# Issuing the later loads after the first rows, with all engine programs in a new order, in a gated cross-attention block

## What was changed

SyncE waits for the rows of the first group (two DMAs of 16 each) where it waited for the first halves of Wq and Wk. The variance of groups 0 and 1 becomes one instruction over four sequences. The banks of several steps are others, and the lists of TensorE, ScalarE, VectorE and GpSimd are in a new order throughout. Both folds of B now stand ahead of group 1's t, the first scores stand after the first three-pass t product, and the first exponential after the sixth copy of t.

```diff
-        var_add = sb("var_add", [P, 1])
+        var_add = sb("var_add", [P, GB])
...
-        T0_BANKS = [bank[n] for n in (4, 5, 6, 7, 4, 1, 2, 3)]
+        T0_BANKS = [bank[n] for n in (4, 5, 6, 7, 4, 1, 2, 5)]
...
-        KVT_BANKS = [bank[n] for n in (2, 6, 7, 6)]
-        FOLD_B = [bank[n] for n in (5, 4, 7, 5)]
-        XT_BANKS = [bank[n] for n in (6, 0, 1, 5, 6)]
+        KVT_BANKS = [bank[n] for n in (2, 3, 7, 7)]
+        FOLD_B = [bank[n] for n in (6, 7, 4, 5)]
+        XT_BANKS = [bank[n] for n in (6, 0, 2, 0, 3)]
...
-            sp.wait_ge(wqk_in[0], 32)
+            sp.wait_ge(raw_in[0], 32)
             sp.dma_start(mask_u8[:, :, :].rearrange("p b f -> p (b f)"), mask).then_inc(mask_in, 16)
             sp.dma_start(raw[:, GB:2 * GB, :], kv_second).then_inc(raw_in[1], 16)
             sp.dma_start(row[:, :, :], rows).then_inc(rows_in, 16)
...
             pe.wait_ge(t0_out_act, 1)
             t_first(4)
+            pe.wait_ge(a_lo_done, 4)
+            scores(0, 0)
             pe.wait_ge(a_copied[1], 1)
-            pe.wait_ge(a_lo_done, 2)
             t_first(5)
             pe.wait_ge(kvT_out, 2)
+            pe.wait_ge(latT_hi_done, 1)
             t_first(6)
-            pe.wait_ge(a_lo_done, 3)
+            pe.wait_ge(t0_out_dve, 1)
             t_first(7)
+            kv_transposes(1)
             pe.wait_ge(t0_out_act, 2)
-            kv_transposes(1)
-            pe.wait_ge(a_lo_done, 4)
-            scores(0, 0)
+            pe.wait_ge(t0_out_dve, 2)
+            b_fold(0)
             pe.wait_ge(t0_out_act, 4)
             scores(0, 1)
-            pe.wait_ge(kvT_out, 4)
+            pe.wait_ge(t0_out_dve, 3)
+            b_fold(1)
+            scores(1, 0)
+            pe.wait_ge(b_lo_done, 1)
             t_beside(1, 0)
...
-                for b in range(GB):
-                    mm = dve.tensor_scalar(kv_w[:, g % 2, b:b + 1], kv_mv[:, g % 2, b, 1:2], var_mul[:, 0:1], var_add[:, 0:1],
-                                           ALU.mult, ALU.add)
-                mm.then_inc(ln_var, 1)
+                if g < 2:
+                    dve.scalar_tensor_tensor(kv_w[:, g, :], kv_mv[:, g, :, 1], var_mul[:, 0:1], var_add[:, :],
+                                             ALU.mult, ALU.add).then_inc(ln_var, 1)
...
             a_lo_part(1)
+            t_first(1)
             statistics(1)
             mean_var(1)
-            variance(1)
             a_lo_part(2)
             a_lo_part(3)
-            t_first(1)
+            t_first(3)
+            variance(1)
+            mask_half(0, 0)
             standardise(1)
-            t_first(3)
+            max_half(0, 0)
+            t_first(7)
             statistics(2)
-            t_first(7)
```

More of the change, by code:

```diff
@@ L572, in _ @@
             t_beside(1, 2)
-            pe.wait_ge(t0_out_dve, 2)
-            kv_transposes(2)
             pe.wait_ge(t0_out_act, 5)
             p_transposes(0, 0)
-            scores(2, 0)
-            pe.wait_ge(t0_out_dve, 3)
+            scores(2, 1)
+            t_beside(1, 3)
+            pe.wait_ge(kvT_out, 4)
             p_transposes(0, 1)
-            t_beside(1, 3)
-            scores(2, 1)
+            pe.wait_ge(b_lo_done, 3)
+            u_half(0, 0)
             t_beside(1, 4)
-            pe.wait_ge(b_lo_done, 2)
@@ L584, in _ @@
-            u_half(0, 0)
-            p_transposes(1, 0)
             scores(3, 0)
             t_beside(1, 5)
+            pe.wait_ge(b_lo_done, 4)
+            u_half(0, 1)
+            kv_transposes(2)
+            t_beside(1, 6)
+            p_transposes(1, 0)
+            p_transposes(1, 1)
+            t_beside(1, 7)
             scores(3, 1)
-            t_beside(1, 6)
-            p_transposes(1, 1)
+            p_transposes(2, 0)
             scores(4, 0)
-            p_transposes(2, 0)
@@ L593, in _ @@
-            t_beside(1, 7)
-            u_half(0, 1)
             u_half(1, 0)
+            u_half(1, 1)
+            p_transposes(2, 1)
             t_beside(2, 0)
             scores(4, 1)
-            u_half(1, 1)
-            p_transposes(2, 1)
             t_beside(2, 1)
+            p_transposes(3, 0)
             scores(5, 0)
+            t_beside(2, 2)
+            pe.wait_ge(kvT_out, 6)
+            kv_transposes(3)
             u_half(2, 0)
-            t_beside(2, 2)
             u_half(2, 1)
-            p_transposes(3, 0)
+            scores(5, 1)
@@ L606, in _ @@
             t_beside(2, 3)
-            scores(5, 1)
+            scores(6, 0)
+            p_transposes(3, 1)
+            u_half(3, 0)
             t_beside(2, 4)
-            u_half(3, 0)
-            p_transposes(3, 1)
+            p_transposes(4, 0)
+            scores(6, 1)
             t_beside(2, 5)
[L612 to L617, removed]
+            u_half(3, 1)
@@ L618, in _ @@
             p_transposes(4, 1)
+            scores(7, 0)
             t_beside(2, 6)
-            pe.wait_ge(b_lo_done, 3)
-            y_quarter(0, 0)
+            p_transposes(5, 0)
+            u_half(4, 0)
             t_beside(2, 7)
[L623 to L626, removed]
             scores(7, 1)
[L628 to L631, removed]
@@ L632, in _ @@
-            y_quarter(0, 2)
             u_half(4, 1)
@@ L636, in _ @@
             pe.wait_ge(kvT_out, 8)
+            y_quarter(0, 0)
+            y_quarter(0, 1)
+            p_transposes(6, 0)
+            p_transposes(6, 1)
+            scores(8, 1)
             t_beside(3, 0)
-            p_transposes(6, 0)
             u_half(5, 0)
-            p_transposes(6, 1)
+            scores(9, 0)
+            u_half(5, 1)
             t_beside(3, 1)
[L642 to L645, removed]
+            scores(9, 1)
@@ L646, in _ @@
             t_beside(3, 2)
             p_transposes(7, 0)
+            u_half(6, 0)
+            t_beside(3, 3)
+            scores(10, 0)
+            u_half(6, 1)
+            t_beside(3, 4)
             p_transposes(7, 1)
-            scores(9, 1)
-            t_beside(3, 3)
-            u_half(6, 1)
+            u_half(7, 0)
             p_transposes(8, 0)
-            scores(10, 0)
-            t_beside(3, 4)
-            u_half(7, 0)
+            t_beside(3, 5)
             scores(10, 1)
-            t_beside(3, 5)
+            p_transposes(8, 1)
@@ L658, in _ @@
             u_half(7, 1)
+            t_beside(3, 6)
             scores(11, 0)
-            t_beside(3, 6)
             u_half(8, 0)
-            p_transposes(8, 1)
             t_beside(3, 7)
             p_transposes(9, 0)
-            y_quarter(0, 3)
+            scores(11, 1)
             p_transposes(9, 1)
             u_half(8, 1)
+            p_transposes(10, 0)
+            scores(12, 0)
+            y_quarter(0, 2)
+            y_quarter(0, 3)
+            scores(12, 1)
+            p_transposes(10, 1)
@@ L668, in _ @@
+            scores(13, 0)
+            u_half(9, 0)
+            u_half(9, 1)
             pe.wait_ge(yT_out, 1)
             y_quarter(1, 0)
[L670 to L676, removed]
+            y_quarter(1, 1)
             p_transposes(11, 0)
             u_half(10, 0)
-            scores(13, 0)
-            y_quarter(1, 1)
-            scores(13, 1)
@@ L682, in _ @@
[L682 to L687, removed]
+            u_half(10, 1)
+            y_quarter(1, 2)
+            p_transposes(11, 1)
+            u_half(11, 0)
+            p_transposes(12, 0)
+            scores(13, 1)
             p_transposes(12, 1)
             u_half(11, 1)
+            p_transposes(13, 0)
+            scores(14, 0)
             u_half(12, 0)
             scores(14, 1)
-            p_transposes(13, 0)
@@ L693, in _ @@
             y_quarter(1, 3)
+            u_half(12, 1)
             p_transposes(13, 1)
-            u_half(12, 1)
             scores(15, 0)
             u_half(13, 0)
-            p_transposes(14, 0)
+            scores(15, 1)
             pe.wait_ge(t_out, 24)
@@ L701, in _ @@
             u_half(13, 1)
-            scores(15, 1)
+            p_transposes(14, 0)
+            pe.wait_ge(pT_lo_done, 28)
+            y_transposes(1)
             pe.wait_ge(yT_out, 2)
@@ L923, in _ @@
             ctx_part(1)
-            exp_half(0, 0)
-            t_beside(1, 0)
             b_hi_part(0)
             b_hi_part(1)
+            b_hi_part(2)
+            b_hi_part(3)
             exp_half(0, 1)
+            t_beside(1, 0)
+            exp_half(1, 0)
             t_beside(1, 1)
-            exp_half(1, 0)
+            exp_half(1, 1)
             t_beside(1, 2)
             pt_hi_half(0, 0)
-            exp_half(1, 1)
+            exp_half(2, 0)
+            t_beside(1, 3)
             pt_hi_half(0, 1)
-            t_beside(1, 3)
@@ L936, in _ @@
-            exp_half(2, 0)
+            u_hi_half(0, 0)
             t_beside(1, 4)
-            u_hi_half(0, 0)
             exp_half(2, 1)
+            t_beside(1, 5)
+            u_hi_half(0, 1)
+            t_beside(1, 6)
             pt_hi_half(1, 0)
-            t_beside(1, 5)
             exp_half(3, 0)
```

(274 more changed lines are left out.)

319 lines of the change are left out of this document (133 added, 186 removed).

## The program it belongs to

```python
# x: (128, 64, 128), ctx: (128, 64, 128), 16 heads of 64, all fp32
lat = layernorm(layernorm(x)) * gl + bl
kv  = concat([layernorm(ctx) * gm + bm, lat], axis=1)       # 128 rows a sequence
q, k, v = lat @ Wq, kv @ Wk, kv @ Wv                        # per head, q scaled by 1/8
sim = q @ k.T                                               # (64, 128) per head, masked
out = softmax(sim) @ v                                      # heads joined
x = x + tanh(g_xattn) * (out @ Wo)
h = gelu((layernorm(x) @ U1) @ V1 + b1)                     # 128 -> 32 -> 512
x = x + tanh(g_ffn) * (((h @ U2) @ V2) + b2)                # 512 -> 32 -> 128
```

## Where the time went without the edit

| | |
|---|---|
| median of 3 runs | 149.46 us (148.41 to 149.59) |
| profiled execution | 148.13 us |
| its span, slowest core | 146.3 us (cores 145.0 to 146.3) |
| TensorE busy | 138.6 us (95%) |
| VectorE busy | 122.0 us (83%) |
| ScalarE busy | 106.2 us (73%) |
| GpSimd busy | 91.2 us (62%) |
| granted TensorE clock | 1.000 on six cores, 0.997 and 0.999 on two |
| chain that ended last | TensorE 73%, VectorE 12%, DMA 8% |

### Profiler output for the unedited kernel

How to read it: one execution, slowest core, us unless ns; L and a number is a source line. 1 busy time by engine, 2 the same in 40 slices (tenths; PEclk the granted TensorE clock), 3 DMA queues, 4 the chain that set the end, 5 groups by cost and what they waited for, 6 DMA issues and landing times.

```text
span 146.3 us, 3113 instructions; the slowest of 8 cores (145.0 to 146.3 us)
## 1 busy us (share of the span) xinstructions
PE 138.6 (95%) x1050; PEld 122.6 (84%) x1050; DVE 122.0 (83%) x330; ACT 106.2 (73%) x277; POOL 91.2 (62%) x109
## 2 busy tenths in 40 slices
PE   6979698899999999999999999999999999999993
PEld 2358597798999989999899999999999998989751
DVE  1557979999899999589899993999999998675663
ACT  1157277799999888797898969495976883486770
POOL 1222887799999254998984799747485478142200
PEclk9999999999999999999999999999999999999999
DMA  4968960000000000000000000000000000000013
GB/s 121 210 136 256 342 169 7 0 0 7 0 0 2 4 0 0 0 4 2 0 0 2 4 0 0 0 4 0 0 0 0 4 0 4 0 0 4 0 36 108
DMA packets 3455, 5.23 MB, mean 36 GB/s; under 512 B 656, under 2 KB 2064, under 8 KB 3440
## 3 DMA queue, kind: packets, MB, share of 16 engines
q1 hardware_dynamic: 2928, 4.38, 10.6%
q10 hardware_dynamic: 512, 0.66, 1.7%
HBM read 4.51 MB, written 0.52 MB: 34 GB/s over the span
## 4 chain that ended last, share of the span: by engine, by line
PE 73%; DVE 12%; DMA 8%; ACT 2%; POOL 2%; issue 1%; ACTq 0%; SPq 0%; DVEq 0%
PE bank L413 17%; PE bank L340 13%; PE bank L342 12%; PE bank L341 12%; PE bank L441 9%; DMA w_qk<-wqT 4%; DMA raw<-kv_second 3%; PE bank L473 3%; DVE neg_max L1155 2%; PE bank L532 1%; DVE kv_st L1092 1%; ACT w_qk L894 1%; DVE kv_w L1105 1%; PE bank L505 1%; DVE w_vo L1220 1%
## 5 line engine op out<-in xcount | busy, mean ns | idle before, releaser
L829 ACT ACTIVATE probs<-bank,neg_max 128x128 f32<-128x128 f32 x128 | 36.7, 390 | 7.9 <-DVE neg_max L1155 7.9
L1539 POOL TENSOR_TENSOR probs<-probs,rsum 128x512 f32<-128x512 f32 x32 | 33.0, 1040 | 8.5 <-DVE rsum L1166 8.0
L413 PE MATMUL bank<-kvT,tT 128*128 128x128 f32 x256 | 33.5, 276 | 0.4 <-ACT probs L829 0.4
L413 PEld LDWEIGHTS bank<-kvT,tT 128*128 128x128 f32 x256 | 31.5, 191 | 1.9 <-ACT probs L829 0.8
L1546 POOL TENSOR_TENSOR half_sum<-probs 128x256 f32<-128x256 f32 x32 | 23.4, 735 | 11.5 <-ACT probs L829 9.2
L1171 DVE TENSOR_TENSOR pt_lo<-bank,pt_hi 128x512 fp32r<-128x512 f32 x32 | 21.6, 681 | 1.8 <-ACT pt_hi L836 1.6
L808 ACT ACTIVATE tT<-bank 128x512 f32<-128x512 f32 x29 | 18.3, 629 | 5.5 <-PE bank L342 5.2
L836 ACT ACTIVATE pt_hi<-bank 128x512 fp32r<-128x512 f32 x32 | 19.9, 628 | 2.9 <-PE bank L342 1.4
L1155 DVE TENSOR_REDUCE neg_max<-bank 128x4 f32<-128x512 f32 x32 | 21.5, 678 | 0.1
L848 ACT ACTIVATE u_hi<-bank 128x512 fp32r<-128x512 f32 x28 | 17.5, 635 | 3.7 <-PE bank L342 3.4
L340 PE MATMUL bank<-latT_hi,a_hi 128*128 128x256 f32 x56 | 17.6, 315 | 1.9 <-DVE a_lo L1130 1.4
(11 more groups left out here) (117 smaller groups left out, 275.7 us busy)
## 6 DMA issues: line engine op xcount, KB each, us to landing
w_qk<-wkT SPq DMA_DIRECT2D x2, 256.0 KB, 4.5
w_qk<-wqT ACTq DMA_DIRECT2D x2, 256.0 KB, 6.3
w_vo<-wvT SPq DMA_DIRECT2D x1, 512.0 KB, 6.0
w_vo<-wo SPq DMA_DIRECT2D x1, 512.0 KB, 6.9
raw<-kv_rest SPq DMA_DIRECT2D x1, 512.0 KB, 8.3
x<-x_in SPq DMA_DIRECT2D x1, 512.0 KB, 9.4
out<-raw SPq DMA_DIRECT2D x3, 128.0 KB, 2.0
raw<-kv_second SPq DMA_DIRECT2D x1, 256.0 KB, 5.0
```

The costliest lines, as they stand in the source:

```text
L413: mm = pe.matmul(sc_bank[h][:, n * P:(n + 1) * P], tT[:, g % 2, k, 2 * c:2 * c + 2, :].rearrange("p h q -> p (h q)"), kvT[:, g % 2, k, :], ...
L829: mm = act.activation(probs[:, e, c, :], sc_bank[h][:, n * P:(n + 1) * P], ACT.Exp, bias=neg_max[:, e, c:c + 1])
L1539: pool.tensor_tensor(v, v, rsum[:, s % 2, HB * h:HB * (h + 1)].unsqueeze(2).to_broadcast([P, HB, KV]), ALU.mult).then_inc(probs_done, 1)
```

## Expected

It took loads and engines to bound the first 30 us, and TensorE to be full from 30 to 120 us. 2.0 + 0.3 - 0.4 = 1.9 us off 149.46 gave 147.6 us, range 146.2 to 149.2 us.

## On the chip

New time over old: 0.9916, so faster.

| | before | after |
|---|---|---|
| median of 11 runs each | 148.69 us | 147.31 us |
| ratio of after to before | | 0.9916, 95% interval 0.9893 to 0.9939 |
| profiled execution | 148.13 us | 147.84 us |
| its spans by core | 145.0 to 146.3 us | 144.7 to 146.0 us |
| TensorE idle from 15 to 30 us, mean of the 8 cores | 1.88 us | 0.94 us |

The change is 0.84% faster: 0.0084 x 148.69 = 1.25 us, with an interval of 0.9 to 1.6 us. The forecast was 1.9 us. The means come from each core's own windows and first starts.

A forecast was written before the change was run, and what follows sets the result against it.

The forecast's parts named there:

- faster by over 1%: Whole kernel: the case that the change makes it faster by over 1%, chance 0.50.
- the case within 1%: Whole kernel: the case that the time stays within 1% of the time before, chance 0.37.
- TensorE is the limit, and idle time at the start is what can be won: TensorE: 2.6 us idle from 15 to 30 us, practically none from 30 to 120 us.
- 2.0 us of 2.6 us of idle time from 15 to 30 us are won: TensorE from 15 to 30 us: earlier loads, moved B folds and shorter variance win 2.0 of 2.6 us idle.
- The second rows, issued 3.8 us earlier, land near 9 us, and VectorE's wait for them goes: Start: second group's rows, issued near 4 us instead of 8.14 us, land near 9 us and cost VectorE no wait.
- V and O weights come earlier too, so that the folds of B can move: Start: earlier weights let both B folds (1.16 us each) and the first scores move where TensorE idled.
- Wq's first half is held back by 0.4 us: Ahead of the first fold: loads issued at 4 us share engines with Wq, an estimated 0.4 us of delay.
- The variance in one instruction saves 0.6 us ahead of the splitting of A: VectorE ahead of A's splitting: one variance instruction in place of four takes off about 0.6 us.
- Some 0.3 us from the last 8 us: Kernel's end: the new order of the last 8 us wins some 0.3 us.

## Looking back

### Why the prediction was right on the whole, and which of its terms were off

The forecast was 147.6 us in a range of 146.2 to 149.2 us, with faster by over 1% as the likeliest of three cases at 0.50. Measured were 147.31 us and a gain of 0.84% (0.6 to 1.1%), so the case within 1%, which had 0.37. The gain forecast was 1.9 us, the measured one 1.25 us. That the two times lie so close is in part luck: the 1.9 us were taken off 149.46 us, the median of three runs, and the median of eleven was 148.69 us, from which they would give 146.8 us.

The main cause of the gain is the new order of the engines' lists, and in it above all the second fold of B (products of Wv and Wo, 1.16 us on TensorE). Before, it stood at 53 us, where TensorE has no idle time (none from 40 to 120 us); after, it stands at 23 us, where TensorE had idled. With the new lists and the old loads the kernel took 0.9883 of the time before (0.9848 to 0.9918). With the new loads and the old lists it took 0.9977 (0.9954 to 1.0001). With the whole change but that fold put back into the middle, at 68 us, it took 1.0016 (0.9987 to 1.0046), so nothing of the gain was left. TensorE's idle time from 20 to 30 us rose from 0.44 to 1.15 us with it, and the fold brought 0.20 us of wait in the middle. The traces say the same without the spread of the start: from the first three-pass product to TensorE's last one it took 127.41 us before, 126.44 us after, 126.44 us with the new lists and the old loads, 127.24 us with the new loads and the old lists, and 127.55 us with the fold put back (means of the eight cores). The other moves in the lists were not taken one by one.

- **TensorE is the limit, and idle time at the start is what can be won.** Right. From 40 to 120 us no core of either kernel idled by more than 0.03 us, and TensorE's last product ended 0.70 us earlier on the mean (142.66 against 143.36 us).
- **2.0 us of 2.6 us of idle time from 15 to 30 us are won.** This is the step that failed most: the term was mis-sized. The 2.6 us were read from the slowest core alone, where TensorE waited 1.4 us for the splitting of A. The mean of the eight cores was 1.88 us, and the change left 0.94 us of it, so 0.94 us were won.
- **The second rows, issued 3.8 us earlier, land near 9 us, and VectorE's wait for them goes.** The landing was wrong: issued 3.3 us earlier on the mean of the cores, they landed at 11.62 us where they had landed at 11.67 us, because they took 7.0 us where they had taken 3.7. More loads were under way beside them: the DMA engines were busy 0.79 of the time from 8 to 12 us before and 0.99 after. The wait went, but it was there on one core only, for 0.9 us; the other seven did not wait for them before. Three cores had waited 0.6 to 1.7 us for the third group's rows, which the forecast did not see; these landed 1.5 us earlier (17.25 against 18.76 us). With the early loads alone the idle time from 15 to 30 us fell by 0.20 us.
- **V and O weights come earlier too, so that the folds of B can move.** They did come 1.9 and 1.3 us earlier, but the move did not need it: with the new lists and the old loads they landed at 15.2 and 17.0 us, and the first fold of B started at 20.0 us, 0.6 us earlier than with the whole change.
- **Wq's first half is held back by 0.4 us.** Right in kind and size with the whole change: the fold of A began 0.42 us later on the mean of the cores (8.21 against 7.79 us). Over all traces it began at 7.77 and 7.79 us in the two kernels with late loads, and at 8.00 to 8.45 us in the six with early loads, one execution each. The Trainium skill, "DMA: Bandwidth & Descriptors", section "Issuing engines are not separate DMA queues", says that DMAs started by different engines run on the same 16 DMA engines and interleave; by that rule a load on SyncE's queue can delay one on ScalarE's, and the trace agrees, at 6.41 us for Wq's first half before and 7.27 us after on the slowest cores.
- **The variance in one instruction saves 0.6 us ahead of the splitting of A.** VectorE's time for it did shrink, from 0.82 to 0.22 us, but in the first group it was done before Wq landed, and in the second the new order puts it behind the splitting. What was gained there is not seen in the start of the first three-pass product, which came 0.27 us later.
- **Some 0.3 us from the last 8 us.** The size was right, the place was wrong. From 120 to 130 us TensorE had idled 0.32 us on the mean and idles no more. From 130 us to its last product it idled 0.10 us before and 0.03 us after, and what follows that product took 2.44 and 2.50 us. No run took this part by itself.
- **What was not foreseen:** VectorE's low part of the first latents, 0.41 us with nothing beside it, took 0.81 to 1.37 us on four of eight cores, as GpSimd's mask or scaling instruction fell beside it. In the kernel before it took 0.66 and 0.87 us on two cores, both beside the mask's instruction. The slowest core after the change had the longest. Where GpSimd was made to wait, it took 0.41 us everywhere.

The terms as measured, on the mean of the eight cores of the two traced executions: TensorE's idle time from its first fold to its last product fell by 1.42 us (of it 0.94 us from 15 to 30 us, 0.08 us from 30 to 40 us, 0.32 us from 120 to 130 us and 0.07 us behind); against it the fold began 0.42 us later, and TensorE's busy time grew by 0.30 us (132.68 against 132.38 us), for which no run shows a cause. That leaves 0.70 us. The times say 0.9 to 1.6 us, but the traced pair is not a typical one: 148.13 us lies 0.56 us below the median of its kernel, and 147.84 us lies 0.53 us above that of its own. The core spans of all executions say 0.9 to 1.2 us: their mean is 145.97 and 146.29 us in two sets of 16 executions of the kernel before, and 145.06 us in the 11 after. Whether the early loads cost anything in the kernel's time stays open, since the ratios 0.9883 without them and 0.9916 with them have intervals that overlap.

### What to carry to other kernels

When one engine is full through the middle of a kernel, look for its work there that depends only on early data, and bring it into the stretches at the start where that engine idles: here 1.16 us of products moved in this way made the gain, and with them moved back it was gone. An idle time read from the slowest core is not the kernel's: read it on every core before it enters a sum. An earlier load is worth only the wait that it ends, and an earlier issue is not an earlier landing: the second rows, issued 3.3 us earlier, landed at the same time, and the load that the first product waits for came later, so that the first fold began 0.42 us later.

### What the runs showed of the hardware

In these kernels a VectorE instruction with two SBUF inputs did not get on while a GpSimd instruction with SBUF inputs ran. In the kernel after, four cores show it: the subtraction of two SBUF tensors, 0.41 us alone, took 0.81, 0.98, 1.05 and 1.37 us, and ended 0.27 or 0.28 us after the GpSimd instruction each time, whether that was the mask's (1.04 us) or the scaling (1.27 us). With both GpSimd instructions held back until it was done, it took 0.41 us on all eight cores. The 0.69 us subtraction that reads PSUM and one SBUF tensor kept its time beside the same mask instruction. The Trainium skill, "SBUF — State Buffer", section "Who interferes with whom", says that a VectorE instruction with two SBUF inputs contends with a GpSimd instruction that reads SBUF, and that the port pair which the two share is an exclusive lock. The trace agrees: the end of VectorE's instruction follows that of GpSimd's, whether it had started 0.19 or 0.50 us after GpSimd's.

With the second fold of B placed in the middle where it had to wait, TensorE stood for 3.9 us, from 63.5 to 67.4 us on core 6. The granted clock was 1.00 up to 68 us, 0.50 (1.2 GHz, half of the full 2.4 GHz) from 69 to 72 us, and 1.00 again from 73 us (the clock is the third number from the end):

```profile
68.00:69.00 1.00, 1.00 (x14) 0.88 (x12) 0.00 (x0) 0.38 (x1) 0.00 (x0) 0.84 0.00 0
69.00:70.00 1.00, 1.00 (x7) 1.00 (x6) 0.74 (x2) 1.00 (x4) 0.00 (x0) 0.50 0.00 0
```

In the kernel before, TensorE's wait of 1.4 us ahead of its first three-pass product at 16.7 us left the clock at 1.00.
